# An attention and expert block on eight cores: the q and k weights moved up the load queue, a shorter warm-up, and three small tensors made by GpSimd

### Which function is being tuned?

```python
def reference(x, Wq, Wk, Wv, Wo, router_w, shared_gate, shared_up, shared_down, w_gate, w_up, w_down):
    # x is (2, 1024, 256) float32
    xn = _layernorm(x, axis=-1)
    x = x + attn(xn, Wq, Wk, Wv, Wo) + ffn(xn, router_w, ...)
    return x

def attn(x, Wq, Wk, Wv, Wo):              # H, KVH, D = 32, 8, 8
    Q, K, V = (x @ Wq.T), (x @ Wk.T), (x @ Wv.T)      # split into heads
    Q, K = rope(Q), rope(K)
    probs = softmax(einsum('bqhd,bkhd->bhqk', Q, K) / sqrt(D))
    return einsum('bhqk,bkhd->bqhd', probs, V) @ Wo.T

def ffn(xf, ...):                          # 8 experts of 128, 2 chosen; one shared expert of 256
    shared = silu(xf @ shared_gate) * (xf @ shared_up) @ shared_down
    combine = top2(softmax(xf @ router_w))
    y = einsum('enf,efd->end', silu(xf @ w_gate) * (xf @ w_up), w_down)
    return shared + einsum('ne,end->nd', combine, y)
```

### What does the change do?

The load of `w_qk` is issued between chunks 1 and 2 of x and not after chunk 3. The identity is no longer read from memory by a transfer of ScalarE's queue; GpSimd makes it with a memset and an `affine_select` ahead of its other fills. The rounded part `x_high` of the core's own `xnT`, which ScalarE made between keeping the first transposes and the second square root, is made by GpSimd just ahead of the low part `x_low`. The matmuls on ones go from 20 to 14 ahead of the first transposes and from 6 to 5 behind them.

```diff
-WARM = 20
-FILL = 6
+WARM = 14
+FILL = 5
...
             for c in range(CHUNKS):
+                if c == CHUNKS - 2:
+                    sp.dma_start(w_qk[:, :, :], wqk).then_inc(w_qk_in, 16)
                 sp.dma_start(res[:, c * CT:(c + 1) * CT, :], x[c]).then_inc(x_in[c], 16)
-            at = P + EXP * EXP
-            sp.dma_start(w_qk[:, :, :], wqk).then_inc(w_qk_in, 16)
+            at = EXP * EXP
             sp.dma_start(w_vr[:, :, :], wvr).then_inc(w_vr_in, 16)
...
         def _(pool):
 
+            pool.memset(ident[:, :], 1.0).then_inc(ones_set, 1)
+            pool.wait_ge(ones_set, 1)
+            pool.affine_select(ident[:, :], ident[:, :], [[-1, P]], ALU.is_equal, 0.0, base=0, channel_multiplier=1
+                               ).then_inc(ident_made, 1)
             pool.memset(v_aug[:, :, :, :], 1.0).then_inc(filled, 1)
...
+            pool.wait_ge(xn_by_vector, CHUNKS + 1)
+            pool.wait_ge(turned_kept, 1)
+            pool.tensor_copy(x_high[:, :, :], xnT[:, :, 0:OWN]).then_inc(x_rounded, 1)
             pool.wait_ge(x_rounded, 1)
-            pool.wait_ge(xn_by_vector, CHUNKS + 1)
             pool.tensor_tensor(x_low[:, :, :], xnT[:, :, 0:OWN], x_high[:, :, :].bitcast(F32), ALU.subtract).then_inc(x_split, 1)
...
-            act.dma_start(ident[:, :], tables[:, 0:P]).then_inc(ident_in, 16)
             act.wait_ge(small_set, 2)
...
             keep_turned(0)
-            act.wait_ge(turned_kept, 1)
-            act.activation(x_high[:, :, :], xnT[:, :, 0:OWN], ACT.Copy).then_inc(x_rounded, 1)
             root(1)
...
+            act.wait_ge(ident_made, 1)
             act.activation(ident_bf[:, :], ident[:, :], ACT.Copy).then_inc(ident_kept, 1)
...
-            pe.wait_ge(ident_in, 16)
+            pe.wait_ge(ident_made, 1)
...
-        tables = np.concatenate([np.eye(P, dtype=f), earlier, *q_rotation, *k_rotation], 1)
+        tables = np.concatenate([earlier, *q_rotation, *k_rotation], 1)
```

More of the change, by code:

```diff
@@ L191, in ffn_attention @@
         x_in = [sem(f"x_in{c}") for c in range(CHUNKS)]
-        ident_in, w_qk_in, rot_q_in, rot_k_in, w_vr_in = (
-            sem("ident_in"), sem("w_qk_in"), sem("rot_q_in"), sem("rot_k_in"), sem("w_vr_in"))
+        ones_set, ident_made = sem("ones_set"), sem("ident_made")
+        w_qk_in, rot_q_in, rot_k_in, w_vr_in = (
+            sem("w_qk_in"), sem("rot_q_in"), sem("rot_k_in"), sem("w_vr_in"))
         earlier_in, w_dn_in, w_o_in = sem("earlier_in"), sem("w_dn_in"), sem("w_o_in")
@@ L276, in _ @@
             sp.dma_start(spread_all[:, :], spread).then_inc(spread_in, 16)
-            sp.dma_start(earlier[:, :], tables[:, P:at]).then_inc(earlier_in, 16)
+            sp.dma_start(earlier[:, :], tables[:, 0:at]).then_inc(earlier_in, 16)
             for m in range(1, FT):
```

### What did one profiled run look like?

The page is one execution under the profiler, slowest core; times in us unless marked ns, Lnnn a source line. Parts: engine busy times, 40 slices in busy tenths (PEclk is TensorE's granted clock), DMA queues, the critical chain, the costliest instruction groups (busy, mean ns, idle before and its releaser), DMA issues.

```text
span 127.5 us, 3001 instructions; the slowest of 8 cores (126.8 to 127.7 us)
## 1 busy us (share of the span) xinstructions
PE 121.1 (95%) x1151; PEld 61.2 (48%) x1151; DVE 103.2 (81%) x154; ACT 94.7 (74%) x185; POOL 68.3 (54%) x106
## 2 busy tenths in 40 slices
PE   5999999899989999999999999999999999999990
PEld 1359787377566554333323232424333233348980
DVE  6498887899998999999899899889889952447171
ACT  4049866945466767999999999999899999990000
POOL 8300369894699499689697194089949120000000
PEclk9999999999999999999999999999999999999999
DMA  2999999630089881010010001012010010012002
GB/s 69 225 290 300 310 344 372 213 90 15 3 267 217 259 292 40 3 41 5 0 41 0 5 0 41 5 41 81 4 46 0 0 46 0 28 43 78 18 3 82
DMA packets 9741, 12.49 MB, mean 98 GB/s; under 512 B 1136, under 2 KB 7040, under 8 KB 9472
## 3 DMA queue, kind: packets, MB, share of 16 engines
q1 hardware_dynamic: 9584, 12.24, 32.0%
q10 hardware_dynamic: 144, 0.07, 0.2%
HBM read 9.41 MB, written 2.89 MB: 97 GB/s over the span
## 4 chain that ended last, share of the span: by engine, by line
PE 79%; DVE 13%; ACT 3%; issue 1%; ACTq 1%
PE psum L949 23%; PE psum L922 14%; DVE unit_max L724 12%; PE psum L896 10%; PE psum L972 6%; PE psum L778 5%; PE psum L934 5%; PE psum L821 3%; PE psum L849 2%; ACT probs L577 2%; PE psum L906 2%; PE psum L808 1%; PE psum L786 1%; PE psum L796 1%; PE psum L840 1%; PE psum L909 1%
## 5 line engine op out<-in xcount | busy, mean ns | idle before, releaser
L724 DVE TENSOR_REDUCE unit_max<-psum 128x2 f32<-128x1024 f32 (+1 forms) x74 | 75.3, 1073 | 4.6 <-PE psum L896 4.1
L577 ACT ACTIVATE probs<-psum 128x512 f32<-128x512 f32 (+1 forms) x119 | 65.6, 641 | 2.3 <-PE psum L922 2.1
L949 PE MATMUL psum<-probs,v_aug 128*32 128x256 f32 x512 | 37.2, 388 | 0.1
L896 PE MATMUL psum<-k_stack,q_stack 51*128 51x512 bf16 x128 | 25.2, 380 | 0.6 <-ACT gu L544 0.6
L922 PE MATMUL psum<-q_stack,k_stack 51*128 51x512 bf16 x128 | 24.6, 384 | 0.5 <-DVE unit_max L724 0.4
L949 PEld LDWEIGHTS psum<-probs,v_aug 128*32 128x32 f32 x512 | 11.9, 108 | 17.2 <-ACT probs L577 6.5
L922 PEld LDWEIGHTS psum<-q_stack,k_stack 51*128 51x128 bf16 x128 | 6.4, 93 | 19.3 <-ACT probs L577 8.5
L417 POOL CAST neg_parts<-neg_max 128x8 bf16<-128x8 f32 x8 | 1.8, 219 | 20.2 <-DVE neg_max L731 20.2
L896 PEld LDWEIGHTS psum<-k_stack,q_stack 51*128 51x128 bf16 x128 | 7.8, 93 | 9.9 <-issue 3.4
L543 ACT ACTIVATE gate<-psum 128x256 f32<-128x256 f32 x10 | 3.8, 384 | 9.4 <-PE psum L934 8.1
L934 PE MATMUL psum<-x_high,w_gu_high 128*128 128x256 f32 x32 | 9.8, 305 | 0.7 <-ACT gu L544 0.6
(11 more groups left out here) (105 smaller groups left out, 148.6 us busy)
## 6 DMA issues: line engine op xcount, KB each, us to landing
gu<-wgu SPq DMA_DIRECT2D x10, 256.0 KB, 8.0
w_dn<-wdn SPq DMA_DIRECT2D x1, 1280.0 KB, 8.2
res<-x SPq DMA_DIRECT2D x4, 256.0 KB, 5.1
xn<-weights_by_expert SPq DMA_DIRECT2D x1, 1024.0 KB, 6.7
heads_out<-heads SPq DMA_DIRECT2D x8, 128.0 KB, 1.9
q_stack<-q_stacks SPq DMA_DIRECT2D x6, 96.0 KB, 4.7
k_stack<-k_stacks SPq DMA_DIRECT2D x12, 48.0 KB, 4.0
spread_all<-spread SPq DMA_DIRECT2D x1, 384.5 KB, 8.8
```

The source lines that it names most:

```text
L577: act.activation(probs[:, i % PSLOTS, part * BLK:(part + n) * BLK], psum[:, bank:bank + n, :].rearrange("p b n -> p (b n)"), ACT.Exp, scal ...
L724: nc.vector.tensor_reduce(unit_max[:, g % 2, a * OT + qt, part:part + n, kh], psum[:, bank:bank + n, :], AX.X, ALU.max).then_inc(max_done, 1)
L896: last = nc.tensor.matmul(pb((PLACE["max", m] + e) % RING), q_stack[rows, p, t, a, qt * P:(qt + 1) * P], k_stack[rows, p, kh * BLK:(kh + 1 ...
L949: last = nc.tensor.matmul(pb(COLLECT)[h * VW:(h + 1) * VW, 0:OWN], v_aug[:, v // 2 * 2 + e, kt, :], probs[:, i % PSLOTS, h * OWN:(h + 1) * ...
```

### How long did it take before?

| | |
|---|---|
| device time, median of 3 | 129.82 us (129.79 to 143.69) |
| profiled execution: its own time | 129.63 us |
| profiled execution: span of the slowest core | 127.7 us |
| spans of the eight cores | 126.8 to 127.7 us |
| granted TensorE clock, all cores | 1.0 |
| busy share PE / DVE / ACT / POOL | 95% / 81% / 74% / 54% |
| chain that ended last | PE 79%, DVE 13%, ACT 3% |
| issue of the four transfers of x, 256 KB each | 0.7 to 2.1 us |
| issue of the q and k weights | 2.58 us |
| statistics of chunks 1 to 3 (L616, L619) end | 9.36 us |
| first transposes, chunk 0 (L786) | start 8.46 us |
| first maxima reduction (L724) | starts 23.69 us |

### What was expected?

Front bounded by TensorE's queue and the second norm step's last x chunk: TensorE's 1.2 us gain shrinks to 0.1 to 0.3 us by late x; 0.4 us taken in all, carried one for one, giving 129.4 us, range 128.6 to 130.3.

### Faster or slower?

Change in run time: +1.1%.

| | before | changed |
|---|---|---|
| device time, median | 129.82 us (129.38 to 130.03, but for one disturbed run) | 131.53 us (130.09 to 131.72) |
| ratio, 95% interval | | 1.0114 (1.0081 to 1.0147) |
| profiled execution: its own time | 129.63 us | 131.53 us |
| profiled execution: span of the slowest core | 127.7 us | 129.6 us |
| spans of the eight cores | 126.8 to 127.7 us | 127.8 to 129.6 us |

The change made the kernel slower: by 1.1% by the ratio, and by 1.7 us between the medians. The first thing to read is the list of the cores, not the page: span and mean granted TensorE clock of each core of the changed kernel.

The account below looks back on a forecast made before the run.

Parts of the forecast that it names:

- TensorE's own work comes 1.2 us sooner: Front: fourteen matmuls on ones end near 7.3 us, not 8.6; first transposes, q projection and v matmuls come about 1.2 us sooner.
- The weights ahead cost the last chunk of x up to 1.5 us, and eat what x_high's move gives the square root: Second norm step: chunk 3 lands at 9.1 us, root starts near 10.35 us, 0.1 us later, instead of 0.9 us sooner.
- The transposes of chunks 1 to 3 nevertheless start 0.1 to 0.3 us sooner: Twelve transposes in the front: TensorE keeps a gain of 0.1 to 0.3 us of its 1.2 us.
- the sum: Second norm step: chunk 3 at 9.1 us, statistics end near 10.3, root near 10.35, first odd tile normalised about 12.65 us.
- The 0.4 us taken as the gain in all: Whole kernel: gain taken as 0.4 us, above the 0.1 to 0.3 us, as chunk 3 may lose less than the bound.
- the bound: Load queue: 320 KB put ahead of chunks 2 and 3 of x cost up to 1.5 us, less what the dropped identity saves.
- The rest turns into a wait for x: TensorE ahead of the twelve transposes: its gain beyond 0.1 to 0.3 us becomes waiting for x.
- A shift of these transposes reaches the end one for one: From the transposes of chunks 1 to 3 on: TensorE is busy nearly throughout, so their shift carries fully to the end.
- x_high on GpSimd lies in idle time: GpSimd in the front: making x_high there, 0.63 us on ScalarE before, falls in idle time.
- The strongest way to the other side: Front: chunk 3 of x loses 2 us, the transposes start 0.7 us late, and the time is 130.6 us.

### Why was the prediction wrong?

The forecast was 129.4 us, 0.4 us less than before, in a range of 128.6 to 130.3 us; the changed kernel took 131.53 us. The main cause of the measured outcome is the place of the q and k weights in the load queue, ahead of the last two chunks of x. With that load alone put back behind chunk 3 of x the kernel took 129.17 us, faster than the 129.82 us before, against 131.53 us for the whole change. The loss of 1.7 us has two terms. About 0.5 us is the late x: with the load moved alone, in the kernel before, it took 130.38 us. About 1.2 us is TensorE's clock on single cores: six more matmuls on ones in the idle time, with all else as changed, took 130.35 us and no core's clock fell. This second term needs the shorter warm-up too, which lets TensorE run dry before the late x: with 20 and 6 matmuls on ones put back, and the weights still early, the kernel took 130.34 us at the full clock.

- *TensorE's own work comes 1.2 us sooner.* Right on core 6, and a little small there: the first transposes came forward by 1.37 us and the v matmuls by 1.59 us. On the other cores the first transposes gained 0.4 to 1.3 us, as TensorE there waited 0.5 to 1.0 us for the normalised chunk 0.
- *The weights ahead cost the last chunk of x up to 1.5 us, and eat what x_high's move gives the square root.* The mechanism was right, and on core 6 the size of the loss too small. The last chunk cost 1.5 us there and 0.9 to 1.5 us on the eight cores. It landed at 9.3 us instead of the 9.1 us forecast, and its two statistics and the aggregates took 1.3 us and not 1.2 us, so they ended at 10.67 instead of 10.3 us. The root started at 10.70 us against 10.26 us before: a loss of 0.44 us, where 0.1 us was forecast.
- *The transposes of chunks 1 to 3 nevertheless start 0.1 to 0.3 us sooner.* This term of the sum failed in sign. They started at 13.15 us against 12.76 us before, 0.4 us later. The root came 0.35 us later than forecast, and with it ScalarE's first tile of the step, at 13.01 instead of 12.65 us. From the end of that tile to the transposes pass another 0.14 us, which the sum left out. With them even the forecast root gives 12.8 us and no gain: on four cores the root came at 10.35 to 10.43 us, as forecast, and the transposes started at 12.80 to 12.88 us, later than before on each of them. The difference that mattered was between two estimates of tenths of a microsecond, one of them a landing time worked out from a mean rate. On the eight cores the last landing before lay between 5.5 and 6.3 us after the issue, and core 6, from which the sum was taken, had 5.7 us. The 0.4 us taken as the gain in all allowed only for x less late than the bound, not for x as late as it or later.
- *The rest turns into a wait for x.* It did, 1.81 us of it on core 6, and 1.1 to 2.0 us on the others. This is the step that failed most: the wait was priced as a gain not made, which is free. On a core where TensorE's granted clock fell to the 1.2 GHz level after it, the next 3.4 us ran at half speed, the twelve transposes took 2.51 instead of 1.49 us and the gate matmuls behind them 1.74 instead of 1.03 us. The Trainium skill, "TensorE: Matmul & The Clock Gate", section "HAM oscillation — how this bites in real kernels", tells of matmul work that starts cold after each wait for a transfer, with waits of some 3 to 5 us. The trace agrees in kind only: here the clock of 0.50 followed a wait of 1.81 us, and it came 0.3 us after the work had started again at 1.00.
- *A shift of these transposes reaches the end one for one.* Right, within some tenths of a microsecond. On core 6 the transposes came 0.39 us late and the low clock added 1.02 us in them and 0.71 us in the gate matmuls, 2.12 us together; the first maxima came 2.14 us late and the span was 1.9 us longer.
- *The slowest core was not thought of.* The clock fell in 8 of 40 core executions, but in 4 of 5 executions of the program, and one such core sets the time: 131.44 to 131.72 us against 130.09 us in the execution without one. An event with a chance of one in five on a core is the likeliest case for the slowest of eight.
- *x_high on GpSimd lies in idle time.* Right: with x late, kernels with and without it took 130.34 and 130.38 us. It could bring nothing while the square root waited for x. With the load back in its place and the rest kept, the root of core 6 starts at 9.61 us, 0.65 us sooner than before. How much of that kernel's gain of 0.5% is x_high's, the identity's or the warm-up's was not tried.
- *The strongest way to the other side*, x later by 2 us and the transposes late by 0.7 us for 130.6 us, named the right transfer, and missed that the end could be worse than the delay: the chunk came 1.5 us later and the transposes 0.4 us, and the time was 131.53 us.

The falls of the clock explain why the executions come in two groups, 130.09 us and 131.44 to 131.72 us. What decides which core falls is not shown. Core 7 idled 1.97 us in the profiled execution, and 0.54 us once more before it, and kept its clock; core 6 fell after a single idle time of 1.81 us. One thing sets core 6 apart there: the faster rate of its matmuls on ones began last, at 6.6 us against 4.4 to 5.4 us on the others. With one fallen core traced, no more can be said. That stays open.

### What carries over to other kernels?

Putting a transfer earlier in a queue makes all behind it later. Here 320 KB of weights, landed 1.3 us before their first use, delayed by 0.9 to 1.5 us the 256 KB that a whole norm step waited for, so ask of each transfer when its first reader is ready, and rank them by that. When a change pulls TensorE ahead of its inputs, look at the idle time that it opens before taking it as free, and where it can't be closed, keep some matmuls on ones in it. In a metric of the slowest core, count how many cores can meet a rare event.

### What did the runs show of the hardware?

- The clock fell after an idle time of 1.81 us, short beside the nearly unbroken work from 1.6 to 11.3 us ahead of it, and 0.3 us after work had started again. It stood at 0.50 for about 3.4 us, though TensorE was busy in them. An idle time of 1.97 us on core 7 left the clock at 1.00. With the long warm-up, with the idle time filled and with the load moved alone, the profiled executions show 0.8 us or less of idle time ahead of the transposes, and in the 16 executions of these three no core was under 0.997. With the weights put back behind x, one core idled 1.24 us ahead of its first transposes, at 6.3 to 7.5 us, and kept its clock.
- The mean clock of a core hardly shows such an event. 0.987 against 1.000 looks like nothing, and it was 1.2 us of device time, since the slow stretch lay on the path that sets the end. The stretches of 2 us show it at once (0.62 and 0.53).
- The clock column does not show the first rise. The matmuls on ones are all alike, and on core 6 they start 0.43 us apart until 6.6 us and 0.21 us apart after it, in both kernels, while the column reads 1.00 throughout. On the other cores of the changed kernel the closer spacing begins at 4.4 to 5.4 us, so their fourteen end sooner. Equal instructions, counted against time, show what the column does not.
- A transfer put ahead in a queue delayed those behind it by at most about its whole time. At the 0.21 MB per us of x before, 320 KB take 1.5 us; they moved the last landing of x by 1.5 us on core 6 (from 7.8 to 9.3 us), by 0.9 us on four others and by 1.1 us on the mean of the eight, with the 64 KB of the identity no longer loaded. The Trainium skill, "DMA: Bandwidth & Descriptors", section "Queues, rings and completion order", says that an engine takes descriptors in ring order. The trace agrees: on every core the weights land (at 7.1 to 7.7 us) before the chunk issued behind them (7.8 to 8.6 us).
